# A two-layer model on one core: the first norm and the projections join the state-space stage, the experts scatter to token order

**Profile.** How to read it: one execution, slowest core, us unless ns; L and a number is a source line. 1 busy time by engine, 2 the same in 40 slices (tenths; PEclk the granted TensorE clock), 3 DMA queues, 4 the chain that set the end, 5 groups by cost and what they waited for, 6 DMA issues and landing times. The chain is left out here.

```text
span 1957.1 us, 22860 instructions
## 1 busy us (share of the span) xinstructions
PE 1572.8 (80%) x7227; PEld 726.0 (37%) x7227; DVE 1335.5 (68%) x1503; ACT 1016.0 (52%) x1654; POOL 1009.4 (52%) x534
## 2 busy tenths in 40 slices
PE   7768888787787788776773956798888898899998
PEld 5222222222222222221362843554444455474443
DVE  3079999999999999999561112566656666347545
ACT  3577766776767777774221423244454545546220
POOL 1169999999999999999533135211011110016000
PEclk8899999989989988997866975779989999979999
DMA  4053344434434433443003232503332122011647
GB/s 147 1 129 95 92 108 109 109 98 109 109 100 107 102 93 82 103 103 92 17 20 101 70 87 59 127 7 83 84 84 70 54 66 62 8 43 22 131 102 139
DMA packets 87599, 162.49 MB, mean 83 GB/s; under 512 B 10854, under 2 KB 41422, under 8 KB 85814
## 3 DMA queue, kind: packets, MB, share of 16 engines
q1 hardware_dynamic: 84310, 152.02, 31.0%
q0 software_dynamic: 3216, 9.51, 1.5%
HBM read 104.05 MB, written 23.79 MB: 65 GB/s over the span
## 5 line engine op out<-in xcount | busy, mean ns | idle before, releaser
L614 POOL TENSOR_TENSOR PR<-H,CS 128x1024 f32<-128x1024 f32 x256 | 598.9, 2369 | 41.0 <-DVE H L590 21.9
L590 DVE TENSOR_TENSOR_SCAN H<-DA,X 128x1024 f32<-128x1024 f32 x192 | 431.1, 2273 | 0.0
L484 PE MATMUL psY<-PR,fold 128*64 128x512 f32 x1024 | 293.5, 667 | 6.5 <-POOL PR L614 6.5
L578 DVE TENSOR_TENSOR X<-DU,psB 128x1024 f32<-128x1024 f32 x192 | 235.7, 1228 | 63.1 <-DMA DU<-ab 39.9
L566 ACT ACTIVATE DA<-DT,negA 128x511 f32<-128x511 f32 x384 | 249.5, 710 | 1.1
L1293 ACT ACTIVATE a_PT<-a_psS 128x512 f32<-128x512 f32 x320 | 181.3, 601 | 126.2 <-PE a_psS L1197 122.4
L1340 DVE TENSOR_REDUCE a_MX<-a_psM 128x1 f32<-128x384 f32 (+3 forms) x352 | 205.8, 635 | 52.3 <-PE a_psM L1212 50.6
L1211 PE MATMUL a_psM<-a_kst,a_qst 72*128 72x512 bf16 (+3 forms) x512 | 143.8, 327 | 12.7 <-DVE a_MX L1340 11.8
L1196 PE MATMUL a_psS<-a_qst,a_kst 75*128 75x512 bf16 (+3 forms) x512 | 139.5, 320 | 15.3 <-DMA a_qst<-m_scratch 14.1
L625 POOL TENSOR_TENSOR XS<-DU,BS 128x1024 f32<-128x1024 f32 x64 | 151.3, 2364 | 0.0
L590 DVE TENSOR_TENSOR_SCAN H<-X,XS 128x1024 f32<-128x1024 f32 x64 | 146.1, 2284 | 3.2 <-POOL XS L625 3.2
(11 more groups left out here) (272 smaller groups left out, 2691.3 us busy)
## 6 DMA issues: line engine op xcount, KB each, us to landing
CS<-c_rows SPq DMA_DIRECT2D x128, 256.0 KB, 3.9
DT<-W SPq DMA_DIRECT2D x64, 256.0 KB, 4.3
DU<-ab SPq DMA_DIRECT2D x64, 256.0 KB, 4.2
BS<-c_rows SPq DMA_DIRECT2D x64, 256.0 KB, 4.4
g_CB<-c_tok SPq DMA_DIRECT2D x32, 512.0 KB, 12.0
scratch_q<-a_partsq SPq DMA_DIRECT2D x24, 384.0 KB
a_qst<-scratch_q SPq DMA_DIRECT2D x8, 1152.0 KB
a_kst<-scratch_k SPq DMA_DIRECT2D x24, 384.0 KB
```

Source lines behind the costliest of these rows:

```text
L484: last = nc.tensor.matmul(psY[h * HP:(h + 1) * HP, n % 2 * T:(n % 2 + 1) * T], fold[:, :], chunk(PR[n % 4], h), start=False, stop=n >= NS - 2)
L578: nc.vector.tensor_tensor(both(X[s % 2][:, :]), DU[p][:, at:at + 2, :], psB[:, :].unsqueeze(1).to_broadcast([P, 2, T]), ALU.mult).then_inc ...
L590: nc.vector.tensor_tensor_scan(H[s % 4][:, :], decay, x, 0.0, ALU.mult, ALU.add).then_inc(scan_done, 1)
L614: nc.gpsimd.tensor_tensor(both(PR[s % 4][:, :]), both(H[s % 4][:, :]), CS[q % 2][:, s // 2 % 2, :].unsqueeze(1).to_broadcast([P, 2, T]), A ...
```

**Old kernel.**

- time, median of 3 runs: 1965.66 us (1961.13 to 1969.02)
- profiled execution: its own time, its span: 1958.82 us, 1957.1 us
- granted clock of TensorE, mean share of full speed: 0.89
- PE, DVE, ACT, GpSimd busy, share of the span: 80%, 68%, 52%, 52%

**Computes.**

```python
h = layernorm(x) * (1 + ca) + sa                  # per batch: mod = silu(c) @ wmod
x_f, x_b = split(h @ w_in.T + b_in)               # 2 directions x 8 batches = 16 units
x = x + ga * ((mamba(x_f) + flip(mamba(flip(x_b)))) @ w_out.T + b_out)
h = layernorm(x) * (1 + cb) + sb
slot = where(rank < capacity, top1 * capacity + rank, trash)     # 8 experts, capacity 641
buf = zeros(8 * capacity + 1, 128).at[slot].set(h)
y = gelu(buf @ W1 + b1) @ W2 + b2                 # per expert
x = x + gb * where(valid, y[slot], 0) * combine_w # back in token order
# then attention and the second expert layer
```

**Patch.** The setup, norm and input-projection stages are dissolved into the state-space stage. There, batch 0 of x is loaded first; means and squares are taken with tokens on the partitions, in groups of 1, 3 and 4 batches; the normalized rows are transposed, scaled and shifted. Batches 0 and 1 are projected ahead of the loop, each later unit inside the loop, by one more matmul and one more ACT pass per unit. Token rows sent to the slots carry their token number (rows of 132 words instead of 128). The expert stage reads these numbers back and scatters each result tile to its tokens' rows; attention loads rows in token order and its leading steps are interleaved in another order. The diff, cut to its core:

```diff
-            setup_stage(nc, ins["x"], ins["pack1"], W, xT, mod, negA, identb)
-            with nc.sbuf_tensor("hT0", [P, N], F32) as hT0:
-                with ExitStack() as zeros:
-                    layernorm_stage(nc, "ln0", W, xT, hT0, ..., aside=zero_slots(nc, zeros, slots))
-                mamba_inputs_stage(nc, W, hT0, XP, convW, diagD, sel, fold, nsel)
-            mamba_stage(nc, W, XP, convW, diagD, negA, sel, fold, nsel, c_rows)
+            mamba_stage(nc, ins["x"], ins["pack1"], W, xT, mod, identb, XP, convW, ..., c_rows, slots, y_tok)
...
+            elif k == "x":      # mamba: PE, once per unit (and ACT's copy with the bias into XP)
+                last = nc.tensor.matmul(pp[:, :], w("w_in")[:, (1 - pv) * P:(2 - pv) * P], XP[:, ds((u + 5 + pv) * XW + PAD, T)], start=True, stop=True)
...
+                pe_inputs(pe, 0)
+                pe_x(pe, 2)
+                pe.wait_ge(parts_made, 3)
+                pe.wait_ge(hp_done, 1)
+                pe_step(pe, "c0", None, 0, 0)
+                pe_dt(pe, 0)
+                pe_x(pe, 3)
+                pe_step(pe, "c1", None, 0, 0)
+                pe_dt(pe, 1)
+                pe_x(pe, 4)
+                pe_xn(pe, 1)
+                pe.wait_ge(dtW_step, 4)
+                pe_step(pe, "d0", None, 0, 0)
+                pe_x(pe, 5)
+                pe_xn(pe, 2)
+                pe_step(pe, "d1", None, 0, 0)
...
+                act_step(act, "silu_u", None, 0, 0)
+                act_square(act, 2)
+                act_deviation(act, 2)
+                act_h(act, 1)
+                act_step(act, "d0", None, 0, 0)
+                act_h(act, 2)
+                act_step(act, "d1", None, 0, 0)
+                act_step(act, "exp", None, 0, 0)
...
+ROW = P + 4
-        htok = sb("htok", [P, NT, P])
+        htok = sb("htok", [P, NT, ROW])
...
+                act.wait_ge(s_loaded[3], 16)         # experts, ACT's DMA queue
+                for e in range(E0):
+                    rows = slots[e * CAP:e * CAP + RT * ROWS, :].rearrange("(r p) d -> p r d", p=ROWS)
+                    act.dma_start(ids[:, e * RT:e * RT + RT, :], rows[:, :, P:ROW].bitcast(U32)).then_inc(ids_loaded, 16)
...
+                dve.wait_ge(ids_loaded, 16 * E0)     # experts, DVE, ahead of its loop of additions
...
-                        pool.dma_start(results[ds((2 * i + q) * CAP, full), :]..., yt[...]).then_inc(stored, 16)
-                        pool.dma_start(results[ds((2 * i + q) * CAP + full, CAP - full), :], yt[...]).then_inc(stored, 16)
+                pool.wait_ge(id_step, 5)
+                for e in range(E0):
+                    for r in range(RT):
+                        pool.wait_ge(yt_ready, RT * e + r + 1 + 2)
+                        nc.gpsimd.indirect_dma_start(y_tok, bass.IndirectOffsetOnAxis(ap=row_at[0:rows, RT * e + r:RT * e + r + 1], axis=0),
+                                                     yt[0:rows, (RT * e + r) * P:(RT * e + r + 1) * P], None).then_inc(stored, 16)
...
-                nc.gpsimd.indirect_dma_start(gtok[:, at, :], None, results, bass.IndirectOffsetOnAxis(ap=gather_at[:, at:at + 1], axis=0)
-                                             ).then_inc(gathered[at // 4], 16)
+                for b in range(B):                   # attention, SyncE
+                    sp.dma_start(gtok[:, 4 * b:4 * b + 4, :], y_tok[1 + b * T:1 + b * T + T, :].rearrange("(k p) d -> p k d", p=P)).then_inc(y_loaded[b], 16)
```

More of the change, by code:

```diff
@@ L81 @@
 OFF4, WIDTH4 = offsets(PACK4)
[L84 to L166, removed]
@@ L169, in zero_slots @@
[L169 to L179, removed]
@@ L383, in mamba_stage @@
         XS = sb("XS", [P, NCH * T])
-        H = [sb(f"H{i}", [P, NCH * T]) for i in range(4)]
-        PR = [sb(f"PR{i}", [P, NCH * T]) for i in range(4)]
+        HS, PRS = sb("H", [P, 4, NCH * T]), sb("PR", [P, 4, NCH * T])
+        H = [HS[:, i, :] for i in range(4)]
+        PR = [PRS[:, i, :] for i in range(4)]
         YZ = sb("YZ", [P, NCH * T])
@@ new lines, in mamba_stage, with pe_x @@
+        tokens = lambda t, g: t[:, 4 * GROUPS_X[g][0]:4 * GROUPS_X[g][1], :]
+        stats = lambda t, g: t[:, 4 * GROUPS_X[g][0]:4 * GROUPS_X[g][1]]
+        spread_out = lambda t, g: stats(t, g).unsqueeze(2).to_broadcast([P, 4 * (GROUPS_X[g][1] - GROUPS_X[g][0]), P])
+        def pe_x(pe, b):
+            for n, (first, _) in enumerate(LOADS_X):
+                if b == first:
+                    pe.wait_ge(x_loaded[n], 16)
+            if b >= 2:
+                pe.wait_ge(xT_ready, b - 1)
+            for k in range(4):
+                last = nc.tensor.transpose(half(X[0], b % 2)[:, k * P:(k + 1) * P], xtok[:, 4 * b + k, :], w("ident"))
+            last.then_inc(xps_ready, 1)
@@ new lines, in pe_mods, with pe_xn @@
+        def pe_mods(pe, first, end):
+            for n in range(first, end):
+                layer, j = divmod(n, 6)
+                last = nc.tensor.matmul((psB if n < 2 else half(X[1], 1))[:, n * B:(n + 1) * B], w(f"wmod{layer}")[:, j * P:(j + 1) * P],
+                                        silu_c[:, layer * B:(layer + 1) * B], start=True, stop=True)
+            last.then_inc(mps_ready, 1)
+        def pe_xn(pe, b):
+            pe.wait_ge(stat_step, 6 + 6 * [b < end for _, end in GROUPS_X].index(True))
+            if b == 1:
+                pe.wait_ge(mod_step, 3)
+            if b >= 2:
+                pe.wait_ge(h_ready, b - 1)
+            for k in range(4):
+                last = nc.tensor.transpose(half(X[1], b % 2)[:, k * P:(k + 1) * P], xn[:, 4 * b + k, :], w("ident"))
+            last.then_inc(nps_ready, 1)
@@ new lines, in pe_inputs, with pe_dt @@
+        def pe_inputs(pe, b):
+            pe.wait_ge(h_ready, b + 1)
+            if b:
+                pe.wait_ge(dtW_step, 4)
+            for k in range(2):
+                nc.tensor.matmul(half(psY, k), w("w_in")[:, k * P:(k + 1) * P], slot(b), start=True, stop=True).then_inc(hp_ready, 1)
+        def pe_dt(pe, part):
+            if part == 0:
+                pe.wait_ge(w_loaded[3], 16)
+                pe.wait_ge(hp_done, 2)
+                for c in range(NCH):
+                    last = nc.tensor.transpose(psY[0:104, c * P:(c + 1) * P], w("xproj")[:, c * 104:(c + 1) * 104], w("ident"))
+            else:
+                pe.wait_ge(dtW_step, 2)
+                for c in range(NCH):
+                    last = nc.tensor.matmul(psY[:, T + c * NCH * P:T + (c + 1) * NCH * P],
+                                            xprojT[96:104, c * P:(c + 1) * P], w("dt_w")[96:104, :], start=True, stop=True)
+            last.then_inc(dtW_step, 1)
@@ new lines, in act_square, with act_deviation, act_h @@
+        def act_square(act, g):
+            act.wait_ge(stat_step, 6 * g + 3)
+            out = small_sq(g)
+            nc.scalar.activation(out, tokens(xn, g).rearrange("p k d -> p (k d)"), ACT.Square).then_inc(root_step, 1)
+        def act_deviation(act, g):
+            act.wait_ge(stat_step, 6 * g + 4)
+            nc.scalar.activation(stats(sd, g), stats(ssq, g), ACT.Sqrt, bias=eps, scale=1.0 / P).then_inc(root_step, 1)
+        def act_h(act, b):
+            act.wait_ge(nps_ready, b + 1)
+            if b == 0:
+                act.wait_ge(mod_step, 2)
+            nc.scalar.activation(slot(b), half(X[1], b % 2), ACT.Identity, scale=mod[:, 0, 1, b:b + 1], bias=mod[:, 0, 0, b:b + 1]).then_inc(h_ready, 1)
@@ new lines, in act_inputs, with act_nsel @@
+        def act_inputs(act, b):
+            for k in range(2):
+                act.wait_ge(hp_ready, 2 * b + k + 1)
+                at = (2 * b + 1 + k) * XW + PAD
+                nc.scalar.activation(XP[:, at:at + T], half(psY, 1)[:, ::-1] if k else half(psY, 0), ACT.Identity,
+                                     bias=w("b_in")[:, k:k + 1]).then_inc(hp_done, 1)
+        def act_nsel(act):
+            pick = w("pick")
+            nc.scalar.mul(nsel[:, 0:32], pick[0:64, :], 0.0)
+            nc.scalar.mul(nsel[:, 96:104], pick[0:64, 0:8], 0.0)
+            nc.scalar.mul(nsel[32:64, 32:64], pick[32:64, :], 0.0)
+            nc.scalar.mul(nsel[0:32, 32:64], pick[0:32, :], -1.0)
+            nc.scalar.mul(nsel[:, 64:96], pick[0:64, :], -1.0)
@@ new lines, in small_sq, with dve_xT, dve_center @@
+        def small_sq(g):
+            if g == 0:
+                return YZ[:, 0:T]
+            wide = 4 * P * (GROUPS_X[g][1] - GROUPS_X[g][0])
+            return DAF[:, 0:wide]
+        DAF = DA[:, :, :, :].rearrange("p a c t -> p (a c t)")
+        squares = lambda g: small_sq(g).rearrange("p (k d) -> p k d", d=P)
+        v = nc.vector
+        def dve_xT(dve, b):
+            dve.wait_ge(xps_ready, b + 1)
+            v.tensor_copy(half(xT, b), half(X[0], b % 2)).then_inc(xT_ready, 1)
+        def dve_center(dve, g):
+            for n, (first, _) in enumerate(LOADS_X):
+                if GROUPS_X[g][0] <= first < GROUPS_X[g][1]:
+                    dve.wait_ge(x_loaded[n], 16)
```

(143 more changed lines are left out.)

388 lines of the change are left out of this document (232 added, 156 removed).

**Estimate beforehand.** The prediction saw DVE running back to back in the state-space stage, about 53 us per unit, and the change acting on two stretches with no engine near full. Terms: -41 + 6 - 25 = -60 us, giving 1906 us, range 1884 to 1932.

**Effect.** Run time went down by 3.3%.

The changed kernel takes 1899.34 us, the median of 4 runs (1897.07 to 1904.92), against 1963.39 us (1959.42 to 1969.02) for the kernel before beside it. The ratio is 0.9666, with a 95% interval of 0.9632 to 0.9699: faster. The profiled execution took 1904.92 us; its span is 1903.1 us, 54.0 us less than before, at a mean granted clock of 0.895.

The account below looks back on a forecast made before the run.

Parts of the forecast that it names:

- start -41: Start to DVE's first multiply: only batch 0 ahead, chain starting near 16 us, first multiply near 67, minus 41 us.
- state-space loop 0: State-space loop: DVE runs back to back, the change adds nothing to its loop, so zero.
- experts +6: Expert stage: plus 4 us for a later last scatter, plus 2 us for loads of token numbers.
- attention -25: Attention, to the end of the row maxima: minus 6 us for plain loads, some 19 us for the lead.
- the 10 us for the other batches' work threaded into the chain: Start: other batches' transposes, squares, shifts and table loads on PE and ACT lengthen unit 0's chain by about 10 us.
- the 41 counted before: Start of the kernel before: the last 41 us before DVE's first multiply are a serial chain for unit 0.
- which have room: State-space loop: one projection per unit goes to PE and ACT, said to have room, so zero is counted.
- +4: Experts: GpSimd issues each indirect transfer in 1.30 us; last scatter issued near 1158 instead of 1154, plus 4 us.
- +2: Start of the expert stage: 16-byte token-number loads may hold DVE's additions and with them PE, plus 2 us.
- the strongest way to a slower kernel: Small loads and scatters stall experts some 30 us, threaded work stretches the first chain another 35: about 1971 us; slower 0.02.
- -6 for plain loads in place of gathers: Attention's beginning: plain loads bring first tokens in about 3 us, where the gather costs about 9; minus 6 us.
- -19 for the lead without waits for them: Attention's lead: all eight batches pass without waits for gathers; maxima and norm remains over some 19 us sooner.

**Why the total came out as forecast, and where its steps did not.**

The forecast was 60 us less, 1906 us in a range of 1884 to 1932; the medians differ by 64 us and the total lies in the range. But of its four terms (start -41, state-space loop 0, experts +6, attention -25) the second and third failed, and the last was too small and left out a stretch; losses of 51 us and gains of 45 us (profiled executions) that it did not contain cancelled each other. That the total came so close is luck.

**The start** was put at -41 us, with the first multiply near 67. It came at 60.66 instead of 108.63, -48. The mechanism is the forecast one: only batch 0 stands ahead of the first scan, and ACT copies its projection at 16.33, as expected. The step that was mis-sized is the 10 us for the other batches' work threaded into the chain: from those copies to the first multiply the kernel took 44.3 us, about 3 more than the 41 counted before.

**The loop** was counted as zero, since the projection goes to PE and ACT "which have room". This step failed: the loop grew by 29.3 us. The room that a busy share shows is no room at the place in the order where work is put. All side products of a unit (its small matmuls beside the scan) share one PSUM bank. The projection was put between two of them, and ACT's copy of it out of the bank behind a logarithm with two table loads. PE stood for 3.2 us at the next side product. Behind the wait the granted clock was 0.50, and that product and the sums after it took 2.7 us more than at 1.00. PE's spread of B over the partitions, which DVE's next multiply reads, stood behind all of it. Turning ACT's order, so that the copy came ahead of the logarithm, with PE's order untouched, shortened the loop from 873.5 to 850.6 us and DVE's wait for the spread from 45.8 to 18.9 us. So 22.9 of the 29.3 us are shown to be this one place in ACT's order. What counts is what stands behind a wait: with the copy moved PE waited 52.8 us for ACT at the side product after that, which stands behind the spread, and DVE's wait for the spread stayed at the 18.9 us. The other 6 us remain; the first unit, 65.4 us with the copy moved against 62.1 before, holds half of them. Moving the projection to the end of the unit helped nothing (887.5 us), since it then waited for the same bank behind the gate projection, ahead of the unit's last folds. The Trainium skill, "Perfetto Trace Analysis", section "Matmuls", says that independent groups of matmuls should rotate through PSUM banks, so that emptying one overlaps the next group's products. The 3.2 us wait in this trace is a case of one shared bank; no run here rotates two. The Trainium skill, "ScalarE activation tables: per-element evaluation and per-set limits", section "What a function is on this engine", says that two functions of different sets are one table load of 1283 ns apart. The table loads in this trace agree, at 1.28 us each.

**The experts** were put at +6 us: +4 because GpSimd takes 1.30 us to issue an indirect transfer and the last one would drain late, +2 for the small loads of token numbers. They cost 27.8. The size was wrong and so was the mechanism. With the 48 indirect transfers made plain, same tiles, same engine, same loads of token numbers (the placement in token order left out), the stretch was 143.1 us, the time of before. The scatters in place of plain transfers therefore cost 27.5 us, not by GpSimd's queue at the end but through DVE and PE, which show gaps of up to 4.1 and 2.6 us, with no wait of the program behind them, while the scatters are issued and move: a pair's second products take 16.4 to 18.3 instead of 10.7 us. Behind a gap the granted clock was 0.51 over a pair's last products, and 1.00 over the whole pair with plain transfers; 11.1 of the 27.5 us are PE's busy time for the same instructions, the rest PE's standing. The loads of the token numbers were in place 11 us ahead of need. A stall of the experts was named as half of the strongest way to a slower kernel ("stall the experts by some 30 us"), with about the right size and as an unlikely case.

**Attention** was put at -25 us by the end of the row maxima: -6 for plain loads in place of gathers, -19 for the lead without waits for them. The -6 held: the first tokens were weighted 2.7 us after the stage's first instruction instead of 9.9. The maxima were over after 88.3 us instead of 127.3, -39.0, so the term was 14 us too small. Its cause was another as well: with plain loads in the old order of the lead the maxima were over after 117.2 us, so the gathers held them up by some 10 us in all, and the other 29 come with the new order. What the forecast left out is the loop behind the lead, 24.6 us shorter, where the change stores the query parts without waiting for the key parts. With that wait put back alone the loop took 412.4 us instead of 387.7, and the kernel 1926.7 instead of 1899.3. PE's waits for the maxima's way through DRAM (12.2 us) came back with it, and those for the key parts fell from 6.7 us to 0.7; all in all PE stood 6.2 us longer. The other 18.5 us are PE's busy time for the same instructions, 367.0 against 348.6 us, at a granted clock of 0.95 against 0.99.

**The main cause of the measured outcome** is threefold: a chain for one batch instead of eight ahead of the first scan (-48.0), attention's new order and plain loads (-38.8), and the early store of the query parts (-24.6), of which a misplaced copy (+29.3 with the rest of the loop) and the indirect scatters (+27.8) give back half. With the copy moved forward alone the kernel took 1882.95 us.

What stays open: what in an indirect scatter holds the other engines, the form or the scattered rows that it writes, as no run took it apart; the last 6 us of the state-space loop; and which moves in attention's new order bring its 29 us.

**What to carry to other kernels.**

Before work is threaded into a loop by the room that an engine's busy share shows, look at which buffer it uses and who empties it: the consumer's place in its own engine's order decides, and one copy behind two table loads cost 2 us in each of 12 units here. Then look at what stands behind the wait: behind the work that others need, PE's longer waits (52.8 us over the loop) left DVE with 18.9 us of waiting, and ahead of it 35.9 us left DVE with 45.8. A scatter that replaces a gather does not come free: price it by a run with plain transfers of the same tiles, as the time may go to engines that have nothing to do with it. Read a large diff to its end for small moves of waits and stores; three stores issued earlier were worth at least as much here (24.6 us) as the whole new start with its loop (48.0 - 29.3 us).

**What the runs showed of the hardware.**

While GpSimd's indirect scatters of 112 rows of 512 bytes ran, DVE had gaps of up to 4.1 us and PE of up to 2.6 us behind which the profile shows no wait of the program, and a pair's products took 16.4 to 18.3 us instead of 10.66; plain transfers of the same tiles from the same engine left no such gaps. The granted clock was 0.51 over the products behind one such gap, and 1.00 over the pair with plain transfers. On GpSimd an indirect transfer took 0.93 us and 0.30 until the next, a plain one 0.53 us.

Over attention's loop the granted clock was 0.99 without PE's waits for the maxima and 0.95 with 12.2 us of them in 412 us; the difference in PE's busy time (18.5 us) is larger than the waits themselves. These waits were not the only influence: with only ACT's copy of the projection moved, and the stores as early, the loop took 396.2 us at 0.97.

In the state-space loop four products took 3.74 us at a granted clock of 0.50, behind a wait of 3.22 us, and 1.88 us at 1.00 without it.
